# A four-layer graph network: the 8-head layers as one block each, with f1 and f2 taken as columns of the projection

**Profiler page.** The page is one execution under the profiler, slowest core; times in us unless marked ns, Lnnn a source line. Parts: engine busy times, 40 slices in busy tenths (PEclk is TensorE's granted clock), DMA queues, the critical chain, the costliest instruction groups (busy, mean ns, idle before and its releaser), DMA issues. The chain is left out here.

```text
span 3411.6 us, 78163 instructions
## 1 busy us (share of the span) xinstructions
PE 3178.3 (93%) x29919; PEld 2964.7 (87%) x29919; DVE 2501.6 (73%) x5155; ACT 2027.5 (59%) x2727; POOL 246.3 (7%) x333
## 2 busy tenths in 40 slices
PE   7999999868999978799999999996699999999995
PEld 4777777658999967799999999994599999999995
DVE  3444444766777769888886787777898888687886
ACT  3222222333333335788788888864588878788882
POOL 0222222210000004000000000002200000000000
PEclk9999999889999989899999999997799999999997
DMA  5344443642121127422122544326622221543341
GB/s 186 126 133 133 125 128 108 209 130 78 48 65 48 54 80 238 124 98 73 57 98 116 192 169 150 145 101 197 195 98 73 98 70 51 215 161 145 145 175 55
DMA packets 183991, 417.05 MB, mean 122 GB/s; under 512 B 77451, under 2 KB 79557, under 8 KB 177599
## 3 DMA queue, kind: packets, MB, share of 16 engines
q1 hardware_dynamic: 152591, 358.71, 32.1%
q10 hardware_dynamic: 31152, 54.81, 4.3%
HBM read 286.30 MB, written 127.17 MB: 121 GB/s over the span
## 5 line engine op out<-in xcount | busy, mean ns | idle before, releaser
L1548 PE MATMUL L3a_acc<-L3a_parts,L3a_above 128*128 128x195 bf16 x5408 | 913.5, 248 | 19.5 <-DVE L3a_above L1322 19.5
L1548 PE MATMUL L2a_acc<-L2a_parts,L2a_above 128*128 128x195 bf16 x5408 | 913.6, 248 | 18.5 <-DVE L2a_above L1322 18.5
L1550 PE MATMUL L2a_acc<-L2a_parts,L2a_below 128*128 128x195 bf16 x5408 | 913.6, 248 | 0.0
L1550 PE MATMUL L3a_acc<-L3a_parts,L3a_below 128*128 128x195 bf16 x5408 | 913.4, 248 | 0.0
L1283 ACT ACTIVATE L2a_sign<-L2a_f_row,L_f 128x896 int8<-128x896 f32 (+1 forms) x832 | 748.1, 976 | 147.3 <-DVE L2a_below L1315 138.4
L1283 ACT ACTIVATE L3a_sign<-L3a_f_row,L_f 128x896 int8<-128x896 f32 (+1 forms) x832 | 746.7, 976 | 132.0 <-DVE L3a_below L1315 123.4
L1548 PEld LDWEIGHTS L3a_acc<-L3a_parts,L3a_above 128*128 128x128 fp8e4 x5408 | 530.0, 98 | 21.4 <-issue 19.4
L1548 PEld LDWEIGHTS L2a_acc<-L2a_parts,L2a_above 128*128 128x128 fp8e4 x5408 | 530.2, 98 | 19.9 <-issue 19.1
L1550 PEld LDWEIGHTS L2a_acc<-L2a_parts,L2a_below 128*128 128x128 fp8e4 x5408 | 530.0, 98 | 0.2
L1550 PEld LDWEIGHTS L3a_acc<-L3a_parts,L3a_below 128*128 128x128 fp8e4 x5408 | 529.9, 98 | 0.2
L421 ACT ACTIVATE ag_maskT<-ag_pT 128x384 fp32r<-128x384 bf16 (+1 forms) x234 | 112.3, 480 | 401.8 <-PE ag_pT L462 385.4
(11 more groups left out here) (272 smaller groups left out, 4932.6 us busy)
## 6 DMA issues: line engine op xcount, KB each, us to landing
L2a_parts<-parts_scratch SPq DMA_DIRECT2D x16, 2912.0 KB, 10.6
L3a_parts<-parts_scratch SPq DMA_DIRECT2D x16, 2912.0 KB, 10.2
ag_adj<-in_adj SPq DMA_DIRECT2D x50, 576.0 KB, 3.8
parts_scratch<-L2a_parts SPq DMA_DIRECT2D x8, 2912.0 KB, 11.3
parts_scratch<-L3a_parts SPq DMA_DIRECT2D x8, 2912.0 KB, 11.2
ag_adj<-in_adj SPq DMA_DIRECT2D x25, 511.5 KB, 5.6
mask<-mask_scratch SPq DMA_DIRECT2D x4, 2912.0 KB, 13.7
mask_scratch<-ag_bytes SPq DMA_DIRECT2D x26, 416.0 KB, 5.9
```

The lines of the kernel that those rows point to most:

```text
L1548: nc.tensor.matmul(acc[:, tile % 8, 0:COLS], high[:, at % W_RING, j % 2, i * P:(i + 1) * P], parts[:, h % 2, j, 0, 0:COLS], start=j == 0, ...
L1550: last = nc.tensor.matmul(acc[:, tile % 8, 256:256 + COLS], low[:, at % W_RING, j % 2, i * P:(i + 1) * P], parts[:, h % 2, j, 1, 0:COLS], ...
```

**Old kernel.**

| what | us |
| --- | --- |
| time, median of 3 runs (3410.37 to 3411.5) | 3411.3 |
| the profiled execution's own time | 3413.37 |
| its span | 3411.6 |
| TensorE busy | 3178.3 (93%) |
| VectorE busy | 2501.6 (73%) |
| ScalarE busy | 2027.5 (59%) |
| GpSimd busy | 246.3 (7%) |
| VectorE busy in 2952 to 3371 (last 16 units of layer 3), of each 26.2 us, mean | 21.21 |
| the same for ScalarE, and for TensorE | 21.09, 26.16 |
| layer 3's products of the projection, first to last start | 2338.2 to 2424.2 |

**Computes.**

```python
def gat_8_heads(x, adj, W, a1, a2, elu):          # layers 2 and 3 (layer 3 without elu)
    Wh = jnp.einsum('nd,hdo->hno', x, W)          # 8 heads of 64 columns
    f1 = jnp.einsum('hno,ho->hn', Wh, a1)
    f2 = jnp.einsum('hno,ho->hn', Wh, a2)
    e = leaky_relu(f1[:, :, None] + f2[:, None, :], 0.2)
    e = jnp.where(adj[None] > 0, e, -9e15)
    h = jnp.einsum('hnm,hmo->hno', softmax(e, axis=-1), Wh)
    return (elu(h) if elu else h) as [n, h * o]

x = layernorm(x + relu(concat(x @ W_self + b_self, (mask @ x / deg) @ W_nb + b_nb) @ W_comb + b_comb))   # layer 0
x = layernorm(x + elu(softmax(where(adj > 0, leaky_relu(f1 + f2 + b2), -1e12)) @ h))                     # layer 1, one head
x = layernorm(x + gat_8_heads(x, adj, L2, elu=True))
x = layernorm(x + gat_8_heads(x, adj, L3, elu=False))
```

**Change tried.** Each 8-head layer becomes one block, without a barrier between projection and attention. GpSimd multiplies a1 and a2 into W during layer 0's first six row tiles, which gives 16 extra columns (W_ext); the projection then has two halves of 264 columns, 256 of h and 8 of f1 and f2. VectorE copies these instead of computing them. The maximum of f2 goes over TensorE: turned, reduced by VectorE, spread by a product with a matrix of ones. The masks of the first group are loaded tile by tile during the projection, and the signs and selections of the first four pairs are made in it. The mean of h is summed over partitions by GpSimd, during the attention. In layer 3 the last group's rows are divided and added to the residual by head, while later units run; only statistics and normalisation are left for the end, on VectorE and ScalarE. In layer 1, V has rows of 528 elements instead of 514, and the projection loses its 8-head branches. The core of the diff:

```diff
-        for n, layer in enumerate(layers, 1):
-            with ExitStack() as whole:
...
+                aggregate(nc, s, m, x, adj, eight)
...
+        for n, layer in enumerate(eight):
+            with ExitStack() as s:
+                heads_layer(nc, s, m, f"L{n + 2}", n, layer, layer["elu"], out)
+            m.end_stage()
...
+            def load_next(n):
+
+                heads = lambda a: a.rearrange("p (h o) -> p h o", h=8)
+                if n > 0:
+                    pool.wait_ge(folded, 20 * n)
+                for c in range(C):
+                    pool.dma_start(heads(next_W[:, c]), eight[n]["W"][c * P:(c + 1) * P]).then_inc(next_here[n], 16)
+                for k in range(2):
+                    pool.dma_start(heads(next_a[:, k]), eight[n][("a1", "a2")[k]].partition_broadcast(P))\
+                        .then_inc(next_here[n], 16)
+
+            def fold_next(job):
+
+                n, k, at = job // 20, job // 10 % 2, job % 10
+                lanes = next_prod[:].rearrange("p c (h o) -> p (c h) o", h=8)
+                by_half = next_prod[:].rearrange("p c (s h o) -> p c s h o", s=2, h=4)
+                if job % 20 == 0:
+                    pool.wait_ge(next_here[n], 16 * (C + 2))
+                if job > 0:
+                    pool.wait_ge(folded, job)
+                if at < C:
+                    ins = nc.gpsimd.tensor_tensor(next_prod[:, at], next_W[:, at], next_a[:, k], ALU.mult)
+                elif at < 9:
+                    w = 32 >> (at - C)
+                    ins = nc.gpsimd.tensor_tensor(lanes[:, :, 0:w], lanes[:, :, 0:w], lanes[:, :, w:2 * w], ALU.add)
+                else:
+                    ins = nc.gpsimd.tensor_tensor(m.W_ext[:, n, :, :, k * 4:k * 4 + 4], by_half[:, :, :, :, 0],
+                                                  by_half[:, :, :, :, 1], ALU.add)
+                ins.then_inc(folded, 1)
...
+                    job = (t - 1) * CHUNKS + c
+                    if 0 <= job < 40:
+                        fold_next(job)
+                        if job == 19:
+                            load_next(1)
...
-def attend_heads(nc, ctx, m, name, H, elu, out):
+def heads_layer(nc, ctx, m, name, n_layer, layer, elu, out):
...
+    HALF = H // 2 * (O + 2)
...
+    AHEAD = S_RING
...
-    SPREAD, LAG = 10, 8
+    SPREAD, LENGTH, LAG = (10, 10, 8) if elu else (8, 10, 8)
...
+            load_y(0)
+            for c in range(C):
+                for k in range(2):
+                    sp.dma_start(W[:, c, k, 0:H // 2 * O].rearrange("p (h o) -> p h o", o=O),
+                                 layer["W"][c * P:(c + 1) * P, k * H // 2:(k + 1) * H // 2]).then_inc(W_here[c], 16)
+                if c == 0:
+                    load_y(1)
+            for t in range(2, T):
+                load_y(t)
+                if t - 4 in range(GROUPS[0][1]):
+                    sp.dma_start(m.mask[:, 0, t - 4].rearrange("p j i -> p (j i)"), m.mask_rows[t - 4])\
+                      .then_inc(mask_here[0], 16)
             for k, (j0, js) in enumerate(PIECES):
+                if k == len(PIECES) - 1:
+                    sp.wait_ge(rows_out, 2)
+                    sp.dma_start(m.rows_late.rearrange("h (t p) -> (h t) p", p=P), turned[0:H * (T - EARLY), 1])\
+                      .then_inc(rows_stored, 16)
+                for p in range(2):
+                    sp.wait_ge(h_stored[p], stored_before(j0 + js, p))
...
+            nc.gpsimd.memset(h_sum[:], 0.0).then_inc(h_summed, 1)
+            for t in range(T):
+                rows = P if t < T - 1 else LAST
+                pool.wait_ge(h_ready, t + 1)
+                pool.wait_ge(h_summed, t + 1)
+                nc.gpsimd.tensor_tensor(h_sum[0:rows], h_sum[0:rows], h_out[0:rows, t % 2], ALU.add).then_inc(h_summed, 1)
+
+            pool.wait_ge(part, parts_made(1))
+            pool.wait_ge(h_summed, T + 1)
+            nc.gpsimd.partition_all_reduce(mean_h[:], h_sum[:], P, RADD).then_inc(mean_summed, 1)
...
+            def normalise_first(t):
+                p = t % 2
+                act.wait_ge(y_here[p], 16 * (t // 2 + 1))
+                if t >= 2:
+                    act.wait_ge(transposed, t - 1)
+                    act.wait_ge(x_stored[p], 16 * (t // 2))
+                nc.scalar.activation(x_out[:, p], y_in[:, p], ACT.Identity, scale=first_rstd[:, t:t + 1],
+                                     bias=shift[:, t:t + 1]).then_inc(x_ready, 1)
...
+            def copy_h(t):
+                p = t % 2
+                act.wait_ge(f_done, 2 * (t + 1))
+                if t >= 2:
+                    act.wait_ge(h_summed, t)
+                    act.wait_ge(h_stored[p], 16 * (t // 2))
+                nc.scalar.activation(h_out[:, p].rearrange("p (s c) -> p s c", s=2), pH(t)[:, :, 0:H // 2 * O],
+                                     ACT.Copy).then_inc(h_ready, 1)
+
+            def store_h(t):
+                act.wait_ge(h_ready, t + 1)
+                act.dma_start(row_tile(m.h, t), h_out[:, t % 2]).then_inc(h_stored[t % 2], 16)
+
+            def make_sign(n, j):
+                (g, h), at = UNITS[n], n * PAIRS + j // 2
+                cnt = GROUPS[g][1]
+                nc.scalar.activation(sign[:, at % S_RING, j % 2, 0:cnt * P // 4].bitcast(I8),
+                                     f1_row[:, n % 2, 0:cnt * P], ACT.Sign, bias=f2[:, h, j:j + 1]).then_inc(sign_made, 1)
...
+            for t in range(T):
+                if t + 2 < T:
+                    normalise_first(t + 2)
+                copy_h(t)
+                if t + 2 < T:
+                    copy_xT(t + 2)
+                store_h(t)
+                if t == EARLY + 3:
+                    act.wait_ge(rows_out, 1)
+                    act.dma_start(m.rows_early.rearrange("h (t p) -> (h t) p", p=P), turned[0:H * EARLY, 0])\
+                       .then_inc(rows_stored, 16)
+                if t == EARLY + 4:
+                    act.wait_ge(rows_stored, 16)
+                    for n in range(2):
+                        t0, cnt = GROUPS[n]
+                        act.dma_start(f1_row[:, n, 0:cnt * P], m.rows_early[0][t0 * P:(t0 + cnt) * P].partition_broadcast(P))\
+                           .then_inc(f_here[n], 16)
+                if t > EARLY + 4:
+                    if t == EARLY + 5:
+                        act.wait_ge(f_here[0], 16)
+                    make_sign(0, t - EARLY - 5)
+            make_sign(0, 2 * AHEAD - 1)
+
+            act.wait_ge(args, 1)
+            nc.scalar.activation(b[:], u[:], ACT.Exp, bias=shifts[:, 0:1]).then_inc(exps, 1)
+            act.wait_ge(exps, 1)
+            nc.scalar.activation(u[:], u[:], ACT.Exp, scale=SLOPE, bias=shifts[:, 1:2]).then_inc(exps, 1)
+            act.wait_ge(f_done, 2 * T)
...
+            for k in range(1, LATE, 2):
+                nc.scalar.activation(late[:, k], late[:, k], ACT.Identity, scale=late_rstd[:, k:k + 1],
+                                     bias=late_shift[:, k:k + 1]).then_inc(late_scale, 1)
...
+            def keep_f(t):
+                dve.wait_ge(projected, t + 1)
+                f1 = f1_early[:, :, t] if t < EARLY else f1_late[:, :, t - EARLY]
+                first = H // 2 * O
+                for k, f in enumerate((f1, f2[:, :, t])):
+                    v.tensor_copy(f.rearrange("p (s h) -> p s h", s=2),
+                                  pH(t)[:, :, first + k * H // 2:first + (k + 1) * H // 2]).then_inc(f_done, 1)
+
+            def turn_out(q):
+                count = H * (EARLY, T - EARLY)[q]
+                dve.wait_ge(turned_out, q + 1)
+                v.tensor_copy(turned[0:count, q], pR(q)[0:count, 0:P]).then_inc(rows_out, 1)
...
+            def add_late_mean(k):
+                if k == 0:
+                    dve.wait_ge(late_here, 16 * LATE)
+                v.scalar_tensor_tensor(out=late[:, k], in0=mean_h[:], scalar=m.empty[:, HELD + k:HELD + k + 1],
+                                       in1=late[:, k], op0=ALU.mult, op1=ALU.add).then_inc(late_ready, 1)
+
+            def settle(h, s):
+
+                total = sums[:, 0:LATE, h]
+                if s == 0:
+                    dve.wait_ge(combined, 2 * (BOTH + H + h + 1))
+                else:
+                    dve.wait_ge(settled, h * 4 + s)
+                if s == 0:
+                    ins = v.tensor_tensor(late_den[:].rearrange("p (t o) -> p t o", o=1), total[:, :, O:E],
+                                          m.empty[:, HELD:T].rearrange("p (t o) -> p t o", o=1), ALU.add)
+                elif s == 1:
+                    ins = v.reciprocal(late_den[:], late_den[:])
+                elif s == 2:
+                    ins = v.tensor_tensor(total[:, :, 0:O], total[:, :, 0:O],
+                                          late_den[:].rearrange("p (t o) -> p t o", o=1).broadcast_to([P, LATE, O]), ALU.mult)
+                else:
+                    dve.wait_ge(late_ready, LATE)
+                    rows = late[:, :, h * O:(h + 1) * O]
```

(150 more changed lines are left out.)

454 lines of the change are left out of this document (263 added, 191 removed).

**Predicted.** TensorE was taken to bound the attention in both 8-head layers and to starve on either side of it. The terms, 3411 - 32 (two layers) - 23 (tail) + 3 (folding), gave 3359 us, with 3338 to 3382 8 times in 10.

**Effect.** Faster: a run takes 1.3% less time than it did.

The time fell from 3411.24 to 3365.97 us (medians of four executions each); the ratio is 0.9866, with a 95% interval of 0.9852 to 0.988. One execution of the four after the change, with a granted clock of 0.52, took 11698.61 us and is left out of the ratio; the others lie between 3365.09 and 3366.53 us, with a median of 3365.41. The prediction was 3359 us, with 3338 to 3382.

What follows compares the result with a forecast made beforehand.

Steps and rivals of the forecast that it cites:

- The tail: End of layer 3, behind TensorE's last product: settled by head, about 17 us instead of 40, so 23 us less.
- Room for it in the last units: Last units of layer 3: the extra VectorE work fits, since VectorE is about 80% busy there.
- The loss at the entry: Entry to attention, 8-head layers: about 15 us lost instead of 34; TensorE starts 8 us after the last product.
- The net per layer: Each of the two 8-head layers: 16 us less net, 32 us for both.
- the gain at the entry: Entry to the attention in each 8-head layer: loss falls from about 34 us to about 15 us.
- the price of the projection: 8-head projections: 528 columns instead of 512, twice as many matmuls and early signs give back about 3 us.
- The early signs on ScalarE: Projection of the 8-head layers: together with the wider product, they give back about 3 us.
- The folding in layer 0: Layer 0: GpSimd's folding may cost 3 us.
- The strongest way to the slower side: GpSimd's 512-column sum takes 262 us, 222 us more in each of two layers: about 3803 us; slower 0.07.

**Why the prediction was right, and where three of its terms were off.**

**The main cause.** The time fell by 45 us because TensorE stands idle for less time in three places. One is the end: from its last product to the end of the span it is 16.4 us instead of 40.0. The other two are the entries into the attention of the 8-head layers: from the last product of the projection to the first of the attention it is 9.65 us instead of 25.1 and 27.9. The longer projections, 4.8 and 4.3 us, take some of it back. With the old ending put back alone the kernel took 3395.25 us instead of 3365.97; its tail was 40.5 us. With f1 and f2 computed by VectorE again (cutting x first, as in the kernel before, TensorE not waiting for f, the wider projection kept) it took 3384.04 us; with the maximum over GpSimd again, 3377.23 us. These are the three largest parts that were tried alone, in this order: 26, 18 and 9 us by their ratios to the kernel before. They say what taking one part out of the finished kernel costs, and are no shares that add up to the 45 us.

**The tail: right.** Behind TensorE's last product, 17 us were forecast instead of 40; it was 16.4. With rows settled by head, what stays behind the last unit is its closing, six statistics of 0.61 us, the moments and three normalisations each on VectorE and ScalarE. The four loads of x on the old chain, 11.3 us together, are part of the gain that the prediction did not name.

**Room for it in the last units: right.** The extra VectorE work was to fit, since VectorE was 80% busy there. The attention of layer 3 took 919.26 us from first to last product against 919.11 before, and 920.5 us with the old ending put back. No price shows; one below some 2 us would be lost in the spread of that stage from run to run.

**The loss at the entry: right in size for layer 3, but its causes do not add up as named.** Forecast were 15 us lost instead of 34, with TensorE starting 8 us after the last product. It started after 9.64 us and lost some 16.6. The prediction named VectorE's work on f, the wait for GpSimd's maximum, the barrier and the loads of V and of the f rows, side by side. By the steps of the entry, 4.0 us (layer 2) and 6.7 us (layer 3) were gained up to VectorE's subtraction of the maximum, 7.2 and 7.0 us from there to the first cutting of V, and 4.3 and 4.6 us from the cutting to the first product.

In the first step VectorE's work on f was hidden. GpSimd's maximum began 5.49 and 5.94 us after GpSimd's last sum of h, and VectorE, done with f, still waited 2.47 and 4.10 us for it. With the maximum over GpSimd put back and f still taken from the projection, the subtraction came 8.9 and 9.0 us after the last product, where it was 8.2 and 11.0 us in the kernel before; with f computed by VectorE and the maximum over TensorE it came after 7.4 to 11.1 us, depending on the order of VectorE's work. Only the two together bring it to 4.2 and 4.3 us.

The other two steps, 11.5 us a layer, are the larger part. Before, VectorE waited 5.35 and 5.20 us for V, which was read behind the barrier, and ScalarE's signs waited 7.95 us in layer 3 for the f rows. Reading V only after the exponentials gave 2.4 to 2.9 us of it back. The barrier and the loading of the f rows were not tried alone, so that the rest is theirs is read from these waits and not shown by a run. The signs and selections made ahead, which were to help as well, are worth nothing that can be measured: with all of them moved behind the maximum the kernel took 3366.92 us.

**The net per layer: too high, 16 us where 10.0 and 13.6 came.** Two terms were mis-sized. The first is the gain at the entry, read from layer 3 and taken for both layers: in layer 2 the way from the last product to the attention was 25.1 us, not 27.9, and gave 15.4, not 18.3. GpSimd's last sum of h, behind which its maximum comes, ended 2.28 us after the last product in layer 2 and 4.64 us after it in layer 3. The second is the price of the projection, forecast at 3 us and measured at 4.8 and 4.3. In layer 3 its tiles follow one another every 3.36 us, where it was 3.19 us in the first half and 3.33 us in the second, the pace at which VectorE cut x; and TensorE stands once for 2.50 and 1.81 us waiting for ScalarE's x. The early signs on ScalarE were forecast as part of that price. Without them the projection was 2.25 us shorter in layer 2 and 0.2 us in layer 3, and stands of 1.77 and 1.63 us remained.

**The folding in layer 0: too high.** Multiplying a1 and a2 into W on GpSimd was given 3 us; layers 0 and 1 end 1.1 us earlier than before, at 1241.20 us. In the traces of the eight edits, which leave these layers alone, they end between 1239.3 and 1243.2 us, so neither a cost nor a gain shows.

**The strongest way to the slower side: did not come.** GpSimd's sum of 512 columns over partitions was to take 64 times the 4.10 us that VectorE had waited for 8 columns. It took 6.19 us (2490.06 to 2496.25 in layer 3), and VectorE reads the result at 2511.2 without a wait. The 4.10 us were no price by the column: 3.67 of them had passed when the record of GpSimd's operation, 0.40 us long, began.

Terms of -23.6 in the two layers instead of -32, -23.6 in the tail instead of -23, and -1.1 in the first layers instead of +3 give the 48.3 us by which the two profiled spans differ. Two errors of opposite sign, 8 and 4 us, left the sum of 52 us 3.7 too high against the spans and 6.7 against the medians, which differ by 45.3: 3366.0 us where 3359 was forecast, inside the range of 3338 to 3382. That the sum is closer than its terms is luck.

**What to carry to other kernels.**

What VectorE computes from a product's result only to reduce it against constants can be put into the weights as further columns: here 16 columns beside 512, in halves of 264, with signs made early on ScalarE, cost 4 to 5 us of projection in a layer. They took VectorE from 19.0 to 5.6 us of 20, and computing f on VectorE in the finished kernel cost 6.8 us more at each entry. Ask of every wait what else is as late: a drain that hides behind a slower operation is worth nothing until that operation goes as well, as here VectorE's work on f behind GpSimd's maximum. Price an entry in each layer from that layer's own rows, since two layers of the same code differed by 2.8 us. What has to wait for the last unit should be cut to what needs all of the data: dividing and adding each head's part while other heads run took 24 us off the end, loading x early included, at no cost that shows in the units.

**What the hardware showed that was not expected.**

GpSimd's reduction over partitions has a price ahead of its record, and it counts from the end of GpSimd's instruction before it. With the maximum over GpSimd put back, the record of the 8-column maximum is 0.39 us long, but it begins 5.92 us after the sum ahead of it, and nothing in the profile accounts for that time. In that run the operand was ready 0.03 us after the sum; in the kernel before the change it came 3.44 us (layer 2) and 2.27 us (layer 3) after it, and the record still began 5.49 and 5.94 us after the sum. A reduction that had stood 69.46 us behind its sum, the one of 512 columns, began 0.14 us after the VectorE instruction that it waited for; its record is 6.19 us. What happens in that time stays open. Through TensorE the 8-column maximum took 1.69 us from operand to use.

VectorE and GpSimd collide on operations with both inputs in SBUF, and the order of the work decides whether they meet. VectorE's 128x512 product took 697 ns in the kernel before, and 1067 ns in the mean when it was started by the same event as GpSimd's sum; with that sum cut to 8 of 512 columns it took 691 ns, and the kernel 3381.47 us instead of 3405.84. Even an 8-column operation of VectorE took 1.23 us in the kernel after: it ran from 2419.39 to 2420.62, while GpSimd's sum ran from 2419.00 to 2420.60. With the signs and selections moved behind the maximum the same operation ended 0.50 us before that sum began, and took 0.17 us:

```profile
2416.92 0.17 DVE L1796 TENSOR_TENSOR L_f_top<-L_f_top,L_f 128x8 f32<-128x8 f32 x1
```

GpSimd in layer 3 of the kernel after (start, us, engine, line; [idle before <-releaser]), that sum and the reduction of 512 columns:

```profile
2419.00 1.60 POOL L1362 TENSOR_TENSOR L_h_sum<-L_h_sum,L_h_out 127x512 f32<-127x512 f32 x1 [1.11 <-ACT L_h_out L1394]
2490.06 6.19 POOL L1366 PARTITION_ALL_REDUCE L_mean_h<-L_h_sum  x1 [69.46 <-DVE L_parts L1602]
```

VectorE's small operation ends 0.02 us behind the sum. By the Trainium skill, page "SBUF — State Buffer", section "Who interferes with whom", the port pair that the two engines share is an exclusive lock; these two ends agree with it.
